# Four-layer linear attention with eight units: one DVE instruction spreads the keys, and both halves of the scores come before the down-projection

### What does this kernel compute?

```python
for l in range(4):
    q, k, v = x @ Wq[l] + bq[l], x @ Wk[l] + bk[l], x @ Wv[l] + bv[l]
    q, k = elu(q) + 1, elu(k) + 1
    # per head: numerator and denominator over all tokens up to this one
    scores = where(causal, q @ k.T, 0)                  # within a chunk
    out = (q @ KV_before + scores @ v) / (q @ Ksum_before + scores.sum(-1) + eps)
    x = layer_norm(x + out @ Wo[l] + bo[l])             # norm 1
    x = layer_norm(x + gelu(x @ W1[l] + b1[l]) @ W2[l] + b2[l])   # norm 2
return layer_norm(x)
```

### Which lines change?

Four things are changed. (1) The keys are spread by one DVE `tensor_tensor` over all four copies, in place of three DVE `tensor_scalar` and one on POOL, and it stands in front of the scan `sum_keys`. (2) `scores(u, 1)` follows `scores(u, 0)`, in front of `mlp_down`; `denominators` moves behind `mlp_down` (but for unit 0); on DVE `mask_scores(u, 1)` moves in front of `residual_sum2(u - 1)`. (3) The PSUM banks of scores, attention output and output projection are dealt anew, so that `scores(u, 0)` no longer waits for the states' copy `s_kv`, and `states` waits for the preceding unit's `s_y1`. (4) One `keep_clock` matmul less in units 2 to 7.

```diff
-        s_ps = [banks[3], banks[4]]
-        o_ps, wo_ps = banks[5][:, 0:T], banks[5][:, T:2 * T]
+        s_ps = [banks[5], banks[3]]
+        o_ps, wo_ps = banks[4][:, 0:T], banks[4][:, T:2 * T]
...
-            def keep_clock(n, bank=4):
+            def keep_clock(n, bank=5):
...
             def states(u):
                 pe.wait_ge(s_ktm, u + 1)
                 pe.wait_ge(s_v, u + 1)
+                if u:
+                    pe.wait_ge(s_y1, u)
...
             def scores(u, i):
-                pe.wait_ge(s_kg, 3 * (u + 1))
-                pe.wait_ge(s_kp, u + 1)
+                pe.wait_ge(s_kg, u + 1)
                 pe.wait_ge(s_qj, 4 * (u + 1))
-                pe.wait_ge(s_kv, u + 1)
+                if i:
+                    pe.wait_ge(s_kv, u + 1)
...
                     if u != 1:
                         project_queries(u)
-                        keep_clock(5)
+                        keep_clock(4 if u else 5)
...
                 if u < UNITS:
                     scores(u, 0)
-                    denominators(u)
+                    if u == 0:
+                        denominators(u)
+                    scores(u, 1)
                 if u:
                     mlp_down(u - 1, (0, 1))
                     if u == UNITS:
                         own_to_features(0)
                     mlp_down(u - 1, (2, 3))
                 if u < UNITS:
-                    scores(u, 1)
+                    if u:
+                        denominators(u)
                     if u == 0:
                         project_keys(1)
                     attend_before(u)
...
             def spread_keys(u):
                 dve.wait_ge(s_k, u + 1)
-                for g in range(3):
-                    dve.tensor_scalar(keys_g[:, u % 2, :, g, :], kT[:, u % 2].rearrange("p (n c) -> p n c", c=C),
-                                      same_g[:, g:g + 1], None, ALU.mult).then_inc(s_kg, 1)
+                keys = kT[:, u % 2].rearrange("p (n c) -> p n c", c=C)
+                dve.tensor_tensor(keys_g[:, u % 2], keys.unsqueeze(2).broadcast_to([128, NC, 4, C]),
+                                  same_g[:, :].unsqueeze(1).unsqueeze(3).broadcast_to([128, NC, 4, C]), ALU.mult)\
+                    .then_inc(s_kg, 1)
...
+                if u < UNITS and u != 1:
+                    spread_keys(u)
                 if u < UNITS:
                     sum_keys(u)
-                    if u != 1:
-                        spread_keys(u)
...
                     prefix_states(u)
                     spread_last_values(u)
                     mask_scores(u, 0)
+                    mask_scores(u, 1)
                 if u:
                     residual_sum2(u - 1)
-                if u < UNITS:
-                    mask_scores(u, 1)
...
-            def spread_last_keys(u):
-                pool.wait_ge(s_k, u + 1)
-                pool.tensor_scalar(keys_g[:, u % 2, :, 3, :], kT[:, u % 2].rearrange("p (n c) -> p n c", c=C),
-                                   same_g[:, 3:4], 1.0, ALU.mult, ALU.mult).then_inc(s_kp, 1)
```

More of the change, by code:

```diff
@@ L245, in build @@
                              "pe_z1T", "pe_h", "pe_y2", "pe_z2T"))
-        s_qe, s_ke, s_qm, s_km, s_q, s_k, s_v, s_vg, s_vd, s_kg, s_kp, s_qj, s_ktm = (
+        s_qe, s_ke, s_qm, s_km, s_q, s_k, s_v, s_vg, s_vd, s_kg, s_qj, s_ktm = (
             sem(n) for n in ("s_qe", "s_ke", "s_qm", "s_km", "s_q", "s_k", "s_v", "s_vg", "s_vd", "s_kg",
-                             "s_kp", "s_qj", "s_ktm"))
+                             "s_qj", "s_ktm"))
         s_kv, s_kc, s_st, s_ks, s_qk, s_p, s_ld, s_iT, s_att = (
@@ L1289, in block_residual @@
                 pool.tensor_tensor(res[:, g], x2[:, g], over_tiles(rows0[:, 0, :]), ALU.add).then_inc(s_res, 1)
-            def spread_last_keys(u):
-                pool.wait_ge(s_k, u + 1)
-                pool.tensor_scalar(keys_g[:, u % 2, :, 3, :], kT[:, u % 2].rearrange("p (n c) -> p n c", c=C),
-                                   same_g[:, 3:4], 1.0, ALU.mult, ALU.mult).then_inc(s_kp, 1)
             def spread_first_values(u):
                 pool.wait_ge(s_v, u + 1)
-                pool.wait_ge(s_kp, u + 1)
                 pool.wait_ge(s_qk, u + 1)
@@ L1347, in _ @@
             for u in range(UNITS):
-                if u == 1:
-                    spread_last_keys(u)
                 if u:
                     residual1(u - 1)
-                if u != 1:
-                    spread_last_keys(u)
                 weigh_key_sums(u)
```

### What does the profiler show before the change?

The page is one execution under the profiler, slowest core; times in us unless marked ns, Lnnn a source line. Parts: engine busy times, 40 slices in busy tenths (PEclk is TensorE's granted clock), DMA queues, the critical chain, the costliest instruction groups (busy, mean ns, idle before and its releaser), DMA issues.

```text
span 188.5 us, 6118 instructions; the slowest of 8 cores (185.6 to 188.5 us)
## 1 busy us (share of the span) xinstructions
PE 166.9 (89%) x2494; PEld 148.2 (79%) x2494; DVE 146.1 (78%) x458; ACT 107.3 (57%) x234; POOL 74.4 (39%) x169
## 2 busy tenths in 40 slices
PE   6486858699799899899899899899899999999992
PEld 6355538588798798798798798788788899999982
DVE  1388757989677987988988979979987373899954
ACT  3254343424954965956956956956936546552452
POOL 7960001751863813813814823833704334100020
PEclk9957558879999999999999999999999999999999
DMA  3999873995000000000000000000000000000000
GB/s 77 219 252 161 256 241 72 362 311 166 5 3 0 3 3 2 3 3 3 0 3 3 0 7 2 3 5 0 5 3 0 3 0 0 2 3 0 0 3 28
DMA packets 7852, 10.45 MB, mean 55 GB/s; under 512 B 1168, under 2 KB 4624, under 8 KB 7696
## 3 DMA queue, kind: packets, MB, share of 16 engines
q1 hardware_dynamic: 7824, 10.06, 19.9%
HBM read 9.93 MB, written 0.13 MB: 53 GB/s over the span
## 4 chain that ended last, share of the span: by engine, by line
PE 50%; DVE 33%; ACT 7%; issue 3%; DMA 3%; POOL 1%; SPq 1%; DVEq 0%; ACTq 0%
PE bank L433 8%; DVE keys_g L1006 7%; PE bank L501 7%; PE bank L550 6%; PE bank L543 5%; PE bank L452 4%; DMA x_in<-in_x 3%; PE bank L393 3%; PE bank L329 3%; PE bank L462 3%; DVE bn L878 3%; DVE k_sum L1012 2%; DVE z L886 2%; PE bank L403 2%; PE bank L439 2%
## 5 line engine op out<-in xcount | busy, mean ns | idle before, releaser
L329 PE MATMUL bank<-ident 128*128 128x128 f32 x172 | 26.8, 301 | 1.5 <-POOL ident L1244 1.5
L329 PEld LDWEIGHTS bank<-ident 128*128 128x128 f32 x172 | 24.5, 211 | 2.4 <-POOL ident L1244 1.5
L433 PEld LDWEIGHTS bank<-queries_j,keys_g 128*128 128x128 f32 x128 | 17.0, 205 | 6.3 <-DVE keys_g L1006 5.3
L433 PE MATMUL bank<-queries_j,keys_g 128*128 128x128 f32 x128 | 18.7, 293 | 3.6 <-DVE kv L1018 3.0
L285 POOL COPY values_g<-v_tm 32x64 f32<-32x64 f32 x64 | 17.4, 272 | 5.2 <-POOL qk_sum L1311 1.7
L664 ACT ACTIVATE lv<-mv,ln_eps 128x2 f32<-128x2 f32 (+1 forms) x24 | 7.1, 295 | 18.7 <-DVE mv L881 17.7
L1316 POOL TENSOR_TENSOR res<-z,rows_l 128x256 f32<-128x256 f32 x8 | 6.4, 802 | 28.3 <-DVE z L886 28.3
L851 ACT ACTIVATE hidden<-bank 128x512 f32<-128x512 f32 x16 | 9.5, 597 | 14.0 <-PE bank L543 14.0
L285 DVE COPY values_g<-v_tm 32x64 f32<-32x64 f32 x64 | 15.6, 244 | 2.0
L550 PE MATMUL bank<-we,hidden 128*128 128x128 f32 x128 | 17.1, 277 | 0.0
L543 PE MATMUL bank<-ownT,we 128*128 128x128 f32 x128 | 16.7, 276 | 0.0
(11 more groups left out here) (190 smaller groups left out, 371.4 us busy)
## 6 DMA issues: line engine op xcount, KB each, us to landing
we<-in_we SPq DMA_DIRECT2D x1, 2048.0 KB, 13.8
rows_l<-in_rows_l SPq DMA_DIRECT2D x1, 1792.0 KB, 14.4
w<-in_w SPq DMA_DIRECT2D x1, 1024.0 KB, 17.7
w_qkv<-in_w_qkv SPq DMA_DIRECT2D x1, 768.0 KB, 7.5
x_in<-in_x SPq DMA_DIRECT2D x2, 128.0 KB, 4.1
w<-in_w SPq DMA_DIRECT2D x1, 256.0 KB, 5.9
w_o<-in_w_o SPq DMA_DIRECT2D x1, 256.0 KB, 15.3
rows<-in_rows SPq DMA_DIRECT2D x1, 192.0 KB, 12.6
```

The lines of the kernel that those rows point to most:

```text
L329: pe.matmul(banks[bank][:, 0:128], ident[:, :], ident[:, :], start=True, stop=True)
L433: mm = pe.matmul(s_ps[i][:, k * 128:(k + 1) * 128], keys_g[:, u % 2, n, :, :], queries_j[:, u % 2, n, :, :], start=True, stop=True)
```

### How long did it take before?

| | |
|---|---|
| median of 3 runs | 190.96 us (189.75 to 192.53) |
| the profiled execution | 190.28 us, span of its slowest core 188.5 us |
| spans of the eight cores | 185.6 to 188.5 us |
| mean granted clock by core | 0.946 to 0.970 |
| busy share | PE 89%, weight loads 79%, DVE 78%, ACT 57%, POOL 39% |
| chain that ended last, by engine | PE 50%, DVE 33%, ACT 7% |
| largest lines of that chain | scores (L433) 8%, keys_g (L1006) 7%, mlp_down (L501) 7% |
| DMA | 10.45 MB, nearly all before 47 us |

### Faster or slower?

Slower: a run takes 1.7% more time than it did.

The changed kernel takes 193.92 us (median of 4, 193.08 to 194.54) where the kernel before took 190.98 us beside it; the ratio is 1.0173, 95% interval 1.0139 to 1.0208. It is slower by 1.7%, some 3 us, which is clear of noise; the interval reaches just past the bound of 2%. The forecast was 188.8 us, in a range of 186.4 to 191.2.

A forecast was written before the change was run, and what follows sets the result against it. The prediction took a chain through DVE and PE as the bound. Six steady units gave 1.8 us, unit 0 some 0.5, unit 1 cost 0.3, one keep-clock matmul less a little: 2.1 us off, 188.8 us, range 186.4 to 191.2.

The forecast's parts named there:

- DVE saves 0.79 us in each unit: Units 2 to 7, keys' spread on DVE: one instruction of about 1.18 us replaces three taking 1.97 us.
- I count about 0.5 us lost again: Second mask, 0.66 us, leaves the gap between second residual's statistics and normalisation empty; about 0.5 us lost per unit.
- the division's wait for PE would vanish: Steady units: about 0.3 us gained per unit, the division's 0.26 us wait for PE vanishing; it then follows the normalisation.
- Unit 0 was to give some 0.5 us: Unit 0, where the spreads stand in front of the first scores: the change was to gain some 0.5 us.
- Unit 1 was to cost 0.3 us more: Unit 1, where the three spreads ran in only 0.87 us: one instruction was to cost 0.3 us more.
- One keep-clock matmul less was to give about as little as unit 0: One keep-clock matmul less was to gain about as little as unit 0's some 0.5 us.
- the sum of 2.1 us: Whole kernel: 1.8 us from six steady units, with unit 0, unit 1 and the keep-clock matmul, makes 2.1 us off.
- The way to the other side that the forecast named: Second scores push down-projection, residual sum and denominators 0.4 us back; DVE idles behind PE and ScalarE in seven units; 193.5 us.

### Why was the prediction wrong?

The forecast was 2.1 us faster, and the kernel became 2.9 us slower, ratio 1.0173. A unit is one group of tokens in one layer, measured from the start of one division of the attention output by its denominators to that of the next; units 2 to 7 are the six steady ones, and the last stretch runs from the last division to the gate of the experts. On the slowest profiled cores (188.5 and 192.3 us) the 3.8 us lie thus: 0.6 in unit 0, 0.5 in unit 1, 1.3 in units 2 to 7 (83.15 to 84.46), 1.3 in the last stretch.

**The main cause** is that two parts of the change meet: the second mask's new place opens a pause of 0.60 us per unit on DVE, and the one-instruction spread, which was to pay for it, saves DVE nothing. In the old order the second mask ran while ScalarE made 1/std of the second residual; in the new one DVE stands idle there. With the mask alone put back, the rest of the change kept, units 2 to 7 fell from 84.5 to 82.06 us, the last stretch from 20.6 to 19.3 us on five cores, and the kernel took 191.74 us, ratio to before 1.0076 (1.0053 to 1.0100) where the whole change has 1.0173. With the old spread put back and the mask left in its new place, units 2 to 7 took 83.68 us and the kernel 191.12 us, ratio 1.0045 (1.0016 to 1.0075). The two intervals overlap, so the times do not say which part costs more. In units 2 to 7 it is the mask's place, 2.4 us against 0.8; the lengthening of units 0 and 1 is mostly the spread's.

**"DVE saves 0.79 us in each unit": this step failed.** The forecast put one instruction over all four copies of the keys in place of three on DVE and kept everything beside it as it was. The size of the one instruction was right, 1.25 us for the estimate of 1.18. But its neighbours were taken at their old durations. POOL adds the shift row at this moment: 0.95 us in the old order, 1.53 us beside the long instruction, and the scan that follows took 1.21 us for 0.74. DVE's small addition to `kv` took 0.53 us for 0.29, as the later end of the scan put POOL's weighting of the key sums beside it; with the scan in front of the spread it took 0.30. DVE's copies of the values took 2.08 us for 1.87, also with the scan in front or POOL's addition left out, and no run shows why. From the queries' map to the first mask DVE took 6.54 us for 6.38: it saved nothing. With POOL's addition left out the scan was 0.74 us again and units 2 to 7 took 81.5 us. With the scan put back in front of the spread, it was 0.74 us but the spread 1.69, and units 2 to 7 took 82.9 us. The Trainium skill, page "SBUF — State Buffer", section "SBUF: two separate sides", says that DVE and GpSimd share one pair of ports as an exclusive lock, held for a whole instruction, and that a DVE instruction with two SBUF inputs takes part in it against a GpSimd one that reads SBUF. By that rule POOL's addition would wait out the spread (to 77.54 us) and then hold the scan until it ends (78.13 us); the trace agrees: with a scan of 0.7 us behind it that gives an end near 78.8, and the scan ended at 78.67 us.

**"I count about 0.5 us lost again" for the gap that the moved mask leaves: right in kind, and near in size**, 0.60 us in the trace. What was wrong is the balance. Set against a saving of 0.79 it left 0.3 us of gain per unit; with a DVE stretch that is 0.16 us longer it left a loss of 0.2 to 0.3 us per unit. With the order changed alone and the old spread kept, the gap cost 0.5 us over six units (83.68 us), and with the spread alone they gained 0.8 us (82.37 us); together they lose 1.3 us (84.5 us). Both changes go for the same 0.26 us in which the division waited for PE, and once it is gone the gap is paid in full: 0.5 less 0.8 would be a gain of 0.3 us, the measured loss is 1.3, and the 1.6 us between them are six times 0.26.

**That the division's wait for PE would vanish, and the division then follow the normalisation, was right.** The keys were ready 1.65 us behind the start of the queries' map for 3.03 us, and the first scores started 2.73 us behind it for 3.51 us. The division starts at 85.90 us, with the normalisation in front of it from 85.38 us for 0.60 us.

**Unit 0 was to give some 0.5 us, since the spreads stand in front of its first scores: wrong.** It lost. The division of unit 0 starts 12.0 to 12.7 us behind its keys (`kT`) on the eight cores, where it was 11.5 to 11.9. Part is the same collision: the normalisation on which unit 0's scores wait now runs beside POOL's weighting, and its two instructions took 1.03 us for 0.59. The rows of after:

```profile
34.71 1.03 DVE L891 TENSOR_SCALAR x<-y_b,mv,rs 128x128 f32<-128x128 f32 x2
34.94 0.72 POOL L1310 TENSOR_TENSOR qk_sum<-qT,k_sum 128x256 f32<-128x256 f32 x1 [22.59 <-DVE k_sum L1018]
```

The loss goes with the spread: with it alone in the kernel before, the unit took 12.1 to 13.0 us, with the order alone 11.5 to 12.2. What is left over differs from core to core with the place of the half-clock stretch near 36 us, and no run separates it.

**Unit 1 was to cost 0.3 us more: right, but small by a third**, 14.67 us for 14.19. The longer spread (1.21 us for 0.87) delays the queries' map and the first residual; alone it made the unit 14.53 us. The new order alone made it 14.35 to 14.45 us, which the forecast had not counted.

**One keep-clock matmul less was to give about as little as unit 0; the sum of 2.1 us leaves 0.1 us for it.** No run isolates it, and none shows a gain. The stretch from the division to the next queries' map took 4.29 us with five such matmuls (the new spread put alone into the kernel before) and with four (the whole change with the mask put back).

**The clock was no term of the sum**, and on the slowest core it is a third of the loss. In the last unit PE waited 1.19 us for the division in front of its output projection, where it had waited 0.14 us, and the granted clock fell from 1.00 to 0.50: 24 records of keep-clock matmuls took 4.31 us for 2.84, and the stretch 20.6 us for 19.3 on five of eight cores. With four more keep-clock matmuls in that pause and nothing else changed, the clock stayed at 1.00 and the stretch took 19.28 us on all eight. In the other kernels PE waited between 0.14 and 0.94 us at this place, and the clock fell there on none of their cores. But the pause is not the whole of it: it was 1.19 to 1.22 us on all eight cores of the changed kernel, and on three of them the clock did not fall there. The kernel with more keep-clock matmuls took 193.32 us, and that gain is not clear of noise, since the clock fell elsewhere: in unit 1 on five cores, and near 184 us on four, which costs 0.9 us. In unit 1, rows of two cores of the changed kernel show the same up-projection at full and at half clock:

```profile
48.91 1.99 PE L493 MATMUL bank<-x1T,w 128*128 128x256 f32 x8
```

```profile
47.35 3.35 PE L493 MATMUL bank<-x1T,w 128*128 128x256 f32 x8
```

Cores whose clock fell in unit 1 are 18 of 48 in the profiled executions of the six kernels with the new spread, and none of 16 in the two with the old one. PE's wait for the first normalisation in that unit is 0.64 to 0.65 us on all of the 48 cores and 0.31 to 0.43 us on the 16. The late fall in the experts' part is on 10 of the 48 and on 1 of the 16. This is why the kernel with the mask put back, 1.1 us ahead of the kernel before in its steady units, is still 1.4 us behind in time: its slowest core (189.4 us) has 16.34 us in unit 1 and 0.9 us more in the experts' part. That the longer wait is a cause in unit 1 too is argued from these counts; no run filled it, and as 30 of the 48 cores had the same wait and no fall, something else has a part.

**The way to the other side that the forecast named** had nearly the time, 193.5 us, but only half of the mechanism. It had the down-projection end 0.4 us later, and DVE wait behind it and behind ScalarE. Counted from the queries' map, the down-projection ended at 6.63 us for 6.86, so 0.23 us sooner, and about 1 us before DVE came to it (near 82.5 and at 83.63 us); DVE was late, and waited for ScalarE only. The new order on PE is no cause either: with the mask put back, the kernel with it took 191.74 us and 82.06 us in units 2 to 7, and the one without it (the spread alone) 191.77 and 82.37 us.

### What carries over to other kernels?

An instruction that stands between a statistic and its use is no load on the chain but its filler; before it is moved, look for what else would fill the gap. A saving on DVE is to be reckoned with its neighbours on POOL: read in the trace which instructions of both overlap, and at what durations, and expect the collision to move with the order rather than to vanish. And two changes that remove the same wait pay once.

### What did the runs show of the hardware?

- The scan of 256 elements took 0.74 us where it started ahead of POOL's addition or where that was left out, and 1.21 us behind a one-instruction spread with the addition beside it. A POOL addition of this shape took 0.72 to 0.73 us by itself, 0.95 us where it started beside the scan and 1.53 us where it started beside the one-instruction spread. The three spreads of 256 elements took 0.87 us together with POOL idle, and 1.97 us with POOL at work.
- A pause of PE of 1.19 to 1.22 us came just ahead of the fall of the granted clock from 1.00 to 0.50 on five cores of eight, and left it at 1.00 on three; with 0.23 to 0.33 us left of it the clock stayed at 1.00 on all eight. The Trainium skill, page "TensorE: Matmul & The Clock Gate", Part 1, tells of a monitor that passes fewer clock pulses when PE has been less busy, with 1.2 and 2.4 GHz as the two levels; the trace agrees with the two levels.
- With both broadcasts in its operands the spread of 1024 float32 elements took 1.19 to 1.25 us, 0.56 us more than a mask of 512 (0.69 us).
